# A two-layer block with a scan: other banks and another order of work at the scan's two ends

**Profiler page.** How to read it: one execution, slowest core, us unless ns; L and a number is a source line. 1 busy time by engine, 2 the same in 40 slices (tenths; PEclk the granted TensorE clock), 3 DMA queues, 4 the chain that set the end, 5 groups by cost and what they waited for, 6 DMA issues and landing times.

```text
span 538.1 us, 8914 instructions
## 1 busy us (share of the span) xinstructions
PE 497.4 (92%) x2828; PEld 398.1 (74%) x2828; DVE 450.5 (84%) x877; ACT 330.3 (61%) x938; POOL 355.0 (66%) x325
## 2 busy tenths in 40 slices
PE   3999999999999999749999999999999999999934
PEld 2854776777677677438997888988988988988814
DVE  6955877895886587899988889999999999989896
ACT  3441242235235225548888889889889889889770
POOL 3970020104204175758999999999999999999850
PEclk9997999999999999979999999999999999999987
DMA  7542333322332332001111111202102121101002
GB/s 218 216 139 82 100 97 104 99 89 97 113 98 93 110 97 89 30 19 40 40 41 40 35 46 39 60 21 60 41 21 60 31 49 40 41 21 40 21 1 79
DMA packets 26819, 37.09 MB, mean 69 GB/s; under 512 B 4496, under 2 KB 12440, under 8 KB 26644
## 3 DMA queue, kind: packets, MB, share of 16 engines
q1 hardware_dynamic: 26772, 36.52, 21.8%
HBM read 25.75 MB, written 1.31 MB: 50 GB/s over the span
## 4 chain that ended last, share of the span: by engine, by line
PE 71%; DVE 10%; POOL 7%; ACT 6%; issue 3%; DMA 3%; SPq 0%; POOLq 0%; DVEq 0%; ACTq 0%
PE bank L593 67%; PE bank L596 4%; DVE shared L1655 3%; POOL shared L524 3%; DMA left_tok<-state_ext 2%; POOL shared L532 1%; DVE bank L1629 1%; DVE ln_stats L1293 1%; POOL shared L539 1%; POOL shared L511 1%; DVE shared L1309 1%; ACT shared L1167 1%; POOL shared L518 1%; POOL state_ext L545 1%; DMA x<-in_x 1%
## 5 line engine op out<-in xcount | busy, mean ns | idle before, releaser
L593 PE MATMUL bank<-xnT_lo,wgu_hi 128*128 128x512 f32 x264 | 120.3, 456 | 3.6 <-DVE logits L1560 3.1
L593 PE MATMUL bank<-w,shared 128*128 128x128 f32 x1024 | 122.7, 278 | 0.2
L593 PEld LDWEIGHTS bank<-w,shared 128*128 128x128 f32 x1024 | 116.7, 192 | 5.9 <-ACT shared L1189 5.8
L593 PE MATMUL bank<-xnT_hi,wgu_lo 128*128 128x512 f32 x264 | 105.3, 399 | 0.0
L593 PE MATMUL bank<-xnT_hi,wgu_hi 128*128 128x512 f32 x264 | 104.4, 396 | 0.0
L524 POOL TENSOR_TENSOR shared<-shared 128x1024 f32<-128x1024 f32 x35 | 84.0, 2399 | 13.2 <-DVE shared L1655 13.2
L593 PE MATMUL bank<-shared 128*128 128x512 f32 (+3 forms) x280 | 89.5, 443 | 1.1 <-ACT shared L1014 1.1
L1041 ACT ACTIVATE bank<-bank 128x512 f32<-128x512 f32 x61 | 35.5, 582 | 81.2 <-PE bank L593 81.1
L1189 ACT ACTIVATE shared<-bank,b 128x512 f32<-128x512 f32 x128 | 82.9, 715 | 0.6 <-PE bank L593 0.6
L1655 DVE TENSOR_TENSOR shared<-shared,bank 128x2048 f32<-128x2048 f32 x36 | 82.0, 2277 | 0.0
L593 PEld LDWEIGHTS bank<-shared 128*128 128x128 f32 x280 | 49.6, 192 | 25.5 <-issue 16.8
(11 more groups left out here) (178 smaller groups left out, 783.3 us busy)
## 6 DMA issues: line engine op xcount, KB each, us to landing
shared<-gate_rows SPq DMA_DIRECT2D x122, 128.0 KB, 2.9
w<-in_w SPq DMA_DIRECT2D x8, 256.0 KB, 3.1
shared<-in_w SPq DMA_DIRECT2D x1, 2048.0 KB, 9.2
left_tok<-state_ext SPq DMA_DIRECT2D x16, 128.0 KB
left_tok<-state_ext SPq DMA_DIRECT2D x8, 224.0 KB
left_tok<-state_ext SPq DMA_DIRECT2D x8, 192.0 KB
shared<-in_wd SPq DMA_DIRECT2D x1, 1088.0 KB, 11.9
x<-in_x SPq DMA_DIRECT2D x4, 256.0 KB, 3.7
```

The lines of the kernel that those rows point to most:

```text
L593: return nc.tensor.matmul(out, lhsT, rhs, start=start, stop=stop)
```

**Timings so far.**

| what | value |
|---|---|
| median of 3 runs | 541.32 us |
| the profiled execution | 539.9 us |
| its span in the profile | 538.1 us |
| TensorE busy | 497.4 us (92%) |
| VectorE busy | 450.5 us (84%) |
| GpSimd busy | 355.0 us (66%) |
| ScalarE busy | 330.3 us (61%) |
| chain that ended last | PE 71%, DVE 10%, POOL 7%, ACT 6% |

**Reference program.**

```python
x = x + L0_attn(norm(x)) * silu(L0_ffn(norm(x)))      # 32 experts, gates per token
xn = norm(x)
x = x + L1_attn(xn) * silu(L1_ffn(xn))                # 8 experts

# L0_ffn: sum over experts e of gate[t, e] * down_e(silu(g_e) * u_e), plus a shared expert
# L1_attn:
q, v = xn @ W_up.T, xn @ W_v.T
d = 1
while d < 512:                                        # 9 levels
    left = concat(identity for d tokens, q[:, :-d])
    q = combine(left, q, W)                           # 4 lanes: scores, softmax, mix, rms norm, + left
    d *= 2
Y = (q * v) @ W_proj.T
# L1_ffn: sum over e of gate[t, e] * (relu(x @ w1_e + b1_e) @ w2_e + b2_e)
```

**Modification.** At the first experts, the turn of the gates comes before the second unit's products, its copy before the second unit's SiLU, and the three products for the gate rows go to banks 4, 7 and 4 and wait for one unit less. At the scan's start, the experts' parts use banks 3, 5, 4, 3 instead of 3, 4, 5, 3, the wait for the logits moves from the second part to the third, and the last logits are read before the mix of slot 1. At the end, gates are turned and biases multiplied in banks of their own and in another order, the additions of the biases and the products of the first states stand at other places of VectorE's order, the four SiLUs come last on ScalarE, the last state is turned in bank 5, and GpSimd adds batches 0 to 2 to `x`. The last product stays in its bank.

```diff
-        gate1T = at(13716, [P, B - 1, N])[0:E1]
+        gate1T = at(13204, [P, B, N])[0:E1]
-        UP = (3, 4, 5, 3)
+        UP = (3, 5, 4, 3)
-        FREE = (3, 4, 5, 7)
-        V1 = (3, 4, 3, 4)
+        TURN, BIAS, V1, FINAL = (3, 4, 5, 3), (4, 5, 3, 7), (4, 5, 4, 5), (0, 1, 2, 5)
+        ROWS = (GB, MISC, GB)
 # GpSimd, at its end
+            for b in range(B - 1):
+                pool.wait_ge(s("o_mul"), b + 1)
+                xb = x[:, b * TB:(b + 1) * TB].rearrange("p j c -> p (j c)")
+                g.tensor_tensor(xb, xb, acc[:, b * TB:(b + 1) * TB].rearrange("p j c -> p (j c)"), ALU.add).then_inc(s("o_done"), 1)
 # TensorE
-                after(pe, s("h0_done"), n)
-                mm(bank[GB][:], unit_sel[:, n * P:(n + 1) * P], gate0T[:, 0]).then_inc(s("gb_mm"), 1)
+                after(pe, s("h0_done"), n - 1)
+                mm(bank[ROWS[n]][:], unit_sel[:, n * P:(n + 1) * P], gate0T[:, 0]).then_inc(s("gb_mm"), 1)
-            gate_up(item(1), 2, 0)
             pe.wait_ge(s("q_cp"), B)
             gates_to_rows(0)
+            gate_up(item(1), 2, 0)
-                if (e, blk, c) == (0, 0, 1):
+                if (e, blk, c) == (0, 0, 2):
                     pe.wait_ge(s("xtok_done"), B)
                     pe.wait_ge(s("log1_in"), 2 * B)
             expert_down(E1 - 1, B - 1, range(TB))
+            turn_gates(B - 1)
             gated_biases(0)
             gated_biases(1)
             sum_channels(k - 1, 2)
+            values(k - 1, 2)
             gated_biases(2)
-            values(k - 1, 2)
-            turn_gates(B - 1)
+            sum_channels(k, B - 1)
             second_values(0)
-            second_values(1)
-            gated_biases(B - 1)
-            sum_channels(k, B - 1)
             values(k, B - 1)
             final_state(0)
+            gated_biases(3)
+            second_values(1)
+            project(0)
+            final_state(1)
             second_values(2)
             second_values(3)
-            final_state(1)
-            project(0)
             final_state(2)
 # ScalarE
-            silu_gate(item(1))
             gates_out0(0)
+            silu_gate(item(1))
...
+            square(k - 3, 0)
+            expo(k - 2, 1)
+            rsqrt(k - 3, 0)
+            scale_tiles(k - 3, 0)
             for b in range(B - 1):
                 gates_out(b)
-            square(k - 3, 0)
-            expo(k - 2, 1)
             gated(E1 - 1, B - 1)
-            rsqrt(k - 3, 0)
-            scale_tiles(k - 3, 0)
             sum_in(k - 1, 2)
+            gates_out(B - 1)
             left_out(k, 3)
-            gates_out(B - 1)
             square(k - 2, 1)
             expo(k - 1, 2)
-            second_values_out(0)
-            second_values_out(1)
             rsqrt(k - 2, 1)
             scale_tiles(k - 2, 1)
             sum_in(k, 3)
-            for b in range(B):
-                act.wait_ge(s("acc_done"), b + 1)
-                a.activation(acc[:, b * TB:(b + 1) * TB], acc[:, b * TB:(b + 1) * TB], ACT.Silu).then_inc(s("gl1_done"), 1)
-            a.preload_act_table_set(EXP_LN)
+            second_values_out(0)
             square(k - 1, 2)
             expo(k, 3)
             rsqrt(k - 1, 2)
             scale_tiles(k - 1, 2)
+            second_values_out(1)
             second_values_out(2)
+            square(k, 3)
             second_values_out(3)
-            square(k, 3)
             rsqrt(k, 3)
+            for b in range(B):
+                act.wait_ge(s("acc_done"), b + 1)
+                a.activation(acc[:, b * TB:(b + 1) * TB], acc[:, b * TB:(b + 1) * TB], ACT.Silu).then_inc(s("gl1_done"), 1)
 # VectorE
-                    tt(h0[:, n % RING], silu_gu[:, i % 2], bank[GB][:], ALU.mult).then_inc(s("h0_done"), 1)
+                    tt(h0[:, n % RING], silu_gu[:, i % 2], bank[ROWS[n]][:], ALU.mult).then_inc(s("h0_done"), 1)
-            slot(1, 1)
-            logits_in(B - 1)
+            slot(1, 1, ahead_of_mix=lambda: logits_in(B - 1))
...
             expert_sum(E1 - 1, B - 1)
-            bias_sum(0)
-            bias_sum(1)
             scores(k - 1, b - 1)
             score_max(k - 1, b - 1)
             softmax_shift(k - 1, b - 1)
+            bias_sum(0)
             square_sum(k - 2, b - 2)
             exp_sum(k - 1, b - 1)
             mix_values(k - 1, b - 1)
             products(k, b)
-            bias_sum(2)
-            bias_sum(3)
+            bias_sum(1)
             scores(k, b)
             score_max(k, b)
             softmax_shift(k, b)
+            gate_state(0)
             square_sum(k - 1, b - 1)
             exp_sum(k, b)
             mix_values(k, b)
...
-            gate_state(0)
+            gate_state(1)
             square_sum(k, b)
-            gate_state(1)
             gate_state(2)
...
-            output(0)
+            bias_sum(2)
+            bias_sum(3)
             gate_state(3)
-            output(1)
-            output(2)
-            output(3)
+            for b in range(B):
+                output(b)
 # output(b): batches 0 to 2 keep the product in acc for GpSimd; batch 3
+                    tt(yb, yb, gb, ALU.mult).then_inc(s("o_mul"), 1)
+                    dve.wait_ge(s("o_mul"), B)
+                    tt(xb, yb, xb, ALU.add).then_inc(s("last_out"), 1)
```

More of the change, by code:

```diff
@@ L280, in build @@
             "g_mm u_mm gb_mm st_gates ld_rows0 ld_rows1 ld_rows2 silu_done gu_done gated_done h0_done dn_mm y0_silu y0T_mm sg_done x1_done "
-            "m1_mm m1_done st_mm st_done head_mul state_done stT_mm stT_cp so_mm so_cp at_mm at_cp at_stat at_var_done "
+            "m1_mm m1_done st_mm head_mul state_done stT_mm stT_cp so_mm so_cp at_mm at_cp at_stat at_var_done "
             "at_pow s_mul s_done polar_ai_done polar_a_mm polar_gx_cp polar_ab_done polar_a2_mm polar_b_done "
-            "polar_x_mm polar_x_cp l1_stat l1_var l1_pow l1_norm x1T_mm x1T_cp log1_mm log1_cp lsub_done "
+            "polar_x_mm polar_x_cp l1_stat l1_var l1_pow l1_norm x1T_mm x1T_cp log1_cp lsub_done "
             "lexp_done gate1_done g1T_mm g1T_cp acc_mm uptok_mm log1_in ld_identity ld_left0 ld_left1 ld_left2 ld_left3 state_mm sumT_cp "
@@ L287, in build @@
             "zr_done zs_done zn_done xtok_done ffn_up ffn_relu ffn_down ffn_gated ffn_acc qT_mm v1_mm "
-            "v1_cp qv_done yp_mm gl1_done o_mul o_done route1_step acc_done ecmp_zero last_mix2 last_z last_zn last_state "
+            "v1_cp qv_done yp_mm gl1_done o_mul o_done last_out route1_step acc_done ecmp_zero last_mix2 last_z last_zn last_state "
         ).split():
@@ L375, in _ @@
             for b in range(B):
-                sp.wait_ge(s("o_done"), b + 1)
+                if b < B - 1:
+                    sp.wait_ge(s("o_done"), b + 1)
+                else:
+                    sp.wait_ge(s("last_out"), 1)
                 sp.dma_start(ov[:, b], x[:, b * TB:(b + 1) * TB, :]).then_inc(s("st_out"), 16)
@@ L834, in turn_gates @@
                 else:
-                    pe.wait_ge(s("ffn_acc"), (E1 - 1) * B)
+                    pe.wait_ge(s("g1T_cp"), 1)
                 pe.wait_ge(s("gate1_done"), 2)
                 for j in range(TB):
-                    last = tr(bank[FREE[b]][0:E1, j * P:(j + 1) * P], gate1[:, b * TB + j])
+                    last = tr(bank[TURN[b]][0:E1, j * P:(j + 1) * P], gate1[:, b * TB + j])
                 last.then_inc(s("g1T_mm"), 1)
             def gated_biases(b):
-                pe.wait_ge(s("g1T_cp"), b + 1)
+                pe.wait_ge(s("g1T_cp"), (2, 3, 4, 4)[b])
+                if b == B - 1:
+                    pe.wait_ge(s("ffn_acc"), (E1 - 1) * B)
                 for j in range(TB):
-                    last = mm(bank[FREE[b]][:, j * P:(j + 1) * P], gate1T[:, b % (B - 1), j * P:(j + 1) * P], b2[:])
+                    last = mm(bank[BIAS[b]][:, j * P:(j + 1) * P], gate1T[:, b, j * P:(j + 1) * P], b2[:])
                 last.then_inc(s("acc_mm"), 1)
@@ L964, in final_state @@
                     pe.wait_ge(s("last_state"), 1)
-                read, count = (("sumT_cp", LEVELS * B), ("prod_done", LEVELS * B), ("mix_done", LEVELS * B), ("v1_cp", 3))[b]
+                read, count = (("sumT_cp", LEVELS * B), ("prod_done", LEVELS * B), ("mix_done", LEVELS * B), ("v1_cp", B))[b]
                 pe.wait_ge(s(read), count)
                 for j in range(TB):
-                    last = tr(bank[b][:, j * P:(j + 1) * P], x_tok[:, b, j])
+                    last = tr(bank[FINAL[b]][:, j * P:(j + 1) * P], x_tok[:, b, j])
                 last.then_inc(s("qT_mm"), 1)
@@ L974, in project @@
                 for j in range(TB):
-                    last = mm(bank[b][:, j * P:(j + 1) * P], qvT[:, b, j * P:(j + 1) * P], l1_w[:, 1])
+                    last = mm(bank[FINAL[b]][:, j * P:(j + 1) * P], qvT[:, b, j * P:(j + 1) * P], l1_w[:, 1])
                 last.then_inc(s("yp_mm"), 1)
             final_state(0)
+            gated_biases(3)
+            second_values(1)
+            project(0)
+            final_state(1)
```

(40 more changed lines are left out.)

**Estimate beforehand.** It took TensorE to set the pace at the first gates and nearly through to the scan, and VectorE to be busy without a break at the scan's start; 3.5 + 0 + 2.3 = 5.8 us, so 535.6 us, range 533.2 to 538.8 us.

**Outcome.** The edit saved 1.7% of the run time.

The kernel after takes 532.49 us (median of 4 executions, 531.15 to 572.33) beside 541.27 us before. The ratio is 0.983, with a 95% interval of 0.9804 to 0.9857: 1.7% faster, or some 9 us. One of the four executions, 572.33 us, had a mean granted clock of 0.84 on TensorE against 0.975 to 0.981 in the others, and the ratio leaves it out; the median of the other three is 531.70 us.

What follows compares the result with a forecast made beforehand.

Steps and rivals of the forecast that it cites:

- the two places where it looked for a gain: The first experts' gates, expected to give 3.5 us, and the end of the scan, expected to give 2.3 us.
- the three terms: Expected gains at the first experts' gates, 3.5 us, the scan's start, 0, and the scan's end, 2.3 us.
- the end: End of the scan: VectorE's waits go, the last state comes about 3.5 us sooner, work ends about 2.3 us sooner.
- the start: First experts' gates: idle times go, about 1.6 us, and the clock probably stays up, up to 2.9 us; counted 3.5 us.
- the clock's term: After the first gates: without the gaps TensorE's clock probably stays up; matmul pairs at half cost, up to 2.9 us more.
- The scan's start: TensorE's 3.08 us wait for the logits goes, but VectorE is busy without a break, so the recurrence gains 0.

**Why the prediction was right in direction and too small.**

The forecast was 535.6 us, with 533.2 us as the lower bound; the kernel takes 532.49 us. Its sum of 5.8 us, taken from 541.32 us, gives 535.5 us. The direction was right, and so were the two places where it looked for a gain, but each of the three terms was too small. In the span the kernel gained 8.7 us, 2.9 us more than the sum: 1.3 us of that is the clock at the first gates, 0.2 us the waits there, 0.7 us the end, and 0.7 us the scan, which was put at nothing.

**Main cause: the first gates, 5.0 of 8.7 us of span, and 3.2 of them by the clock.** The forecast gave the start 3.5 us: 1.6 us for two waits that go (the rows add up to 1.51 us), and so 1.9 us of a possible 2.9 us for the clock, since it was only "probably" to stay up. In the traces the part from the keys and values of batch 0 to the mix of slot 0 went from 196.01 to 190.98 us. Before, TensorE waited 0.66 us for a copy and 0.85 us for VectorE to release the one bank, was busy for 2.48 us of the 4 us from 38 to 42 us, and was then granted 0.67 and 0.50 of its clock until 50 us. After, it was busy throughout and kept 1.00.

That the clock is a cost by itself was shown by filling the two gaps with useless matmuls: the gate products began as late as before, the clock stayed at 1.00, and the part took 3.19 us less (the whole kernel 538.51 us beside 540.28 us in the median). With the order and the banks at the first gates changed alone it took 5.12 us less (the kernel 537.23 us beside 540.28 us), and the difference, 1.9 us, is the waits. Eight kernels were traced, one execution of each: in the four with both waits or the second alone the clock fell there, in the four without them or with filled gaps it stayed at 1.00.

The step of the forecast that failed is the size of the clock's term: it was discounted by a doubt to 1.9 us, and it measured 3.2 us, more even than the 2.9 us that were held possible. The trace of before had the low clock for some 7 us, and a matmul pair of 1.12 us taking 2.07 us.

The Trainium skill, page "TensorE: Matmul & The Clock Gate", section "A second HAM failure mode: psum-queue depth-cycling", tells of a kernel in which TensorE is idle for a moment between groups of matmuls so often that its clock goes up and down. The trace of before agrees in kind, with fewer gaps: two waits of under 1 us each stand ahead of one fall to a granted clock of 0.50.

**The end: 3.0 us, where 2.3 us were forecast.** The mechanism was right in the main: VectorE's waits of 1.71 and 1.70 us shrink to 0.59 us and nothing, and the table load and the SiLUs leave the path of the last squares. The last state comes 4.2 us sooner after the turn of layer 1's gates (31.16 us before, 26.94 us after; forecast about 3.5 us). What the forecast did not have is the clock here. Ahead of the last state, TensorE's projection of the first batch ran at 0.50 before and at 1.00 after:

```profile
524.45 2.08 PE L593 MATMUL bank<-l_w,shared 128*128 128x128 f32 x8 [5.62 <-DVE shared L1720]
```

```profile
516.62 1.16 PE L602 MATMUL bank<-l_w,shared 128*128 128x128 f32 x8 [1.75 <-DVE shared L1728]
```

The turned state for which VectorE waited 1.70 us before stood behind those 2.08 us. How much of the 0.7 us above the forecast this makes was not tried. The rest was foreseen: two biases, the last SiLUs and GpSimd's adds take back a part. GpSimd's third add ends 33.82 us after that turn, VectorE's last add before ended 37.76 us after it, so 3.9 us sooner, where 2.3 us were forecast for it; and 0.9 us of that are lost behind it, for which the forecast had no term. The likely reason is that the store of batch 2 waits for GpSimd's add and the store of batch 3 stands behind it in the queue, though its data were ready 1.26 us sooner (524.53 against 525.79 us); this is read from the program's order of the stores and was not tried by itself. With the end alone changed, the part from the turn of the gates to the end of the span took 37.46 us, against 40.44 us before and 37.43 us in the whole change, so it needs nothing of the start. With the first gates and the end changed, but not the scan's start, the kernel took 532.12 us beside 540.34 us: the two add up.

**The scan's start: 0.36 us, where nothing was forecast.** The forecast let TensorE's wait for the logits go and expected nothing of it, since VectorE is busy there without a break. That is nearly so, but before it waited for a square on ScalarE:

```profile
247.13 0.62 ACT L1167 ACTIVATE shared<-shared 128x512 f32<-128x512 f32 x1
...
247.43 0.22 DVE L1638 TENSOR_TENSOR shared<-bank,smax 128x64 f32<-128x64 f32 x1
247.78 0.70 DVE L1644 TENSOR_REDUCE z_ms<-shared 128x16 f32<-128x528 f32 x1
```

In these lines of the timeline before, the sum starts at 247.78 us, right after the square's end at 247.75 us and 0.35 us after the step ahead of it started. After, the square ends at 241.56 us, well ahead, and the sum starts 0.14 us after that step (242.31 to 242.45 us), most likely because TensorE's earlier parts let ScalarE's ReLUs run sooner. That is 0.21 of the 0.36 us. How long this wait is goes with the clock: in three other traces with the old start, in which TensorE ran at the low clock for longer there, it was 1.01 to 1.02 us, and the two mixes lay 17.76 or 17.77 us apart instead of 16.90 us, while both traces with the new start have 16.54 us. With this part alone changed the kernel took 539.19 us beside 540.34 us, a ratio of 0.9983 (0.9956 to 1.001), so the times alone do not show its worth.

The remaining 0.35 us, in the long part of the scan, are no more than the spread, and so luck: the kernels traced took 248.76 to 249.19 us from the mix of slot 2 to the turn of layer 1's gates, and the two ends of that range are kernels in which the scan itself is alike.

**What stays open** is how often the kernel before loses the clock at the first gates. Of 25 executions in one session 24 went from 536.46 to 543.50 us, those with the gates changed alone from 535.79 to 537.86 us, and only single ones were traced. The two near 536.5 us had a mean granted clock of 0.978 over the whole execution, the others 0.961 to 0.975; whether they kept it at the gates isn't known. So the 5.0 us of the start hold against an execution that loses the clock; with the gates alone changed the median was 3.1 us better.

**What to carry to other kernels.**

Where a short chain of hand-offs leaves TensorE idle for less than a microsecond, look at the granted clock behind it (in one trace a single wait of 0.85 us was left, and the clock fell as with two): the waits cost 1.9 us here, the matmuls behind them 3.2 us more. Filling such gaps with useless matmuls did not delay the work behind them here and tells the two apart, before anything is reordered. When times scatter, compare traces by stretches between the same instructions: the first stretch repeated within 0.1 us here among kernels with the same first gates, while whole executions of one kernel differed by 7 us.

**What the runs showed of the hardware.**

TensorE's clock does not rise and fall at the same instruction in every execution: in the unchanged first 24 us, the same matmul of 128x512 took 0.39 us in one trace and 0.63 us in another, and 1.9 us were won or lost by that alone. That it was the clock is read from these durations: 0.63 us is also what such a matmul took at a granted clock of 0.50 (43.49 us before). The Trainium skill says on the page "TensorE: Matmul & The Clock Gate", section "What's actually happening", that the monitor behind the clock runs freely and is not set anew when a kernel starts; these traces agree with it.

GpSimd's adds of 128x512 float32 took 3.71 us for three against 0.69 us for one on VectorE. The third ended 1.26 us after VectorE's own last add, so the adds were the last work to end. Whether moving them off VectorE was a gain by itself isn't shown, as no run left them there with the rest of the new end; three more adds of 0.69 us behind VectorE's last at 524.53 us would end at about 526.6 us, against 525.79 us, which is an estimate from these rows.
